# Spectrum, mix and inverse in one block, and other counts of unread products

### What is the reference?

```python
# x: (4, 128, 64, 64); T = 4096 tokens of 128 channels, all float32
x = x + conv_attention_7x7(group_norm(x))              # layer 0
t = to_tokens(x)
t = t + attn_ffn(ln(t))                                # layer 1: two layer norms around a small MLP
u = ln(t)
y = sum over i of weights[i] * (                       # weights: softmax and argmax of 4 options
        spectral(u[:T // frac_i], sigma, phi, Mpp[i], Mpm[i])   # rfft of 8192, 16 filters, irfft
        + sum over j < 3 of shift(u, j) @ M_u[i][j])
x = from_tokens(t + y)
```

### What does the change do?

1. The barriers between spectrum, mix and inverse go: one block, `mix_channels`, holds all three. Turn 0 waits for the copies of W by semaphore; the inverse waits for the scatters and for the gated table by semaphore. The spectrum and the inverse use the mix's PSUM banks (`ring`, `psX`, `psO`). The loads of `gi`, `res` and `f2g` are issued at the start of the spectrum.
2. Unread products of 352 columns: in the drain 6 are added, 40 become 70 and 60 become 34; in the mix head 8, 4, 4 and 4; ahead of the last outputs 42; between them and the inverse 34.
3. Turn 1 goes from ahead of the first product to behind the first bank, and its copy behind `begin`.
4. The last scatter is issued half by SyncE, half by ScalarE.
5. In VectorE's drain the first norm's statistics (`dve_fin2`) of strip A stand between `dve_mid4` and `dve_mid4c`; those of B keep their place.

```diff
@@ pe_drain
             for f in range(FT - DRAIN_LAG, FT):
                 pe_output(pe, C_, f)
+            pe_warm(pe, 6)
             pe_back(pe, B_, False)
-            pe_warm(pe, 40)
+            pe_warm(pe, 70)
             pe_back(pe, C_, False)
-            pe_warm(pe, 60)
+            pe_warm(pe, 34)
@@ dve_drain
             dve_mid4(v, mch, C_)
+            dve_fin2(v, fch, A_)
             dve_mid4c(v, mch, C_)
...
                 if k == B_:
                     dve_fin1(v, k)
                     dve_keep_x1b(v, C_)
-                for part in (dve_fin2, dve_fin2b, dve_fin3, dve_fin4, dve_fin4b, dve_fin5):
+                    dve_fin2(v, fch, k)
+                for part in (dve_fin2b, dve_fin3, dve_fin4, dve_fin4b, dve_fin5):
                     part(v, fch, k)
@@ channel_mix, now mix_channels: SyncE
             for blk in range(NMIX):
-                scatter(blk)
-            sp.wait_ge(table_in, 16)
-            sp.wait_ge(res_in, 32)
-            for n in range(2):
-                sp.wait_ge(yt_in[n], 16 * NMIX)
+                scatter(sp, blk, 0)
+                if blk < NMIX - 1:
+                    scatter(sp, blk, 1)
+            store(sp, 0)
+            sp.wait_ge(stored, 16 * 2 * NSTORE)
@@ TensorE
+            def unread(bank, n):
+                for _ in range(n):
+                    pe.matmul(bank[:, 0:SPARE], f1[:, 0, 0, :], f1[:, 0:4].rearrange("p t h c -> p (t h c)")[:, 0:SPARE],
+                              start=True, stop=True)
...
             def turn(blk):
-                if blk:
+                if blk == 0:
+                    pe.wait_ge(w_act, NG)
+                    pe.wait_ge(w_dve, NG)
+                else:
                     pe.wait_ge(x_lo, blk)
...
+            for w in range(NG):
+                transform(w)
+            unread(psO, 8)
             turn(0)
+            unread(psO, 4)
             inputs(0)
+            unread(psO, 4)
             rest(0)
-            turn(1)
+            unread(psO, 4)
             for blk in range(NMIX):
                 pe.wait_ge(x_hi, blk + 1)
                 pe.wait_ge(x_lo, blk + 1)
                 for w in range(NBANKS):
                     products(blk, w)
+                    if blk == 0 and w == 0:
+                        turn(1)
...
+            unread(psX, 42)
             outputs(NMIX - 1)
+            unread(psX, 34)
+            pe.wait_ge(o_copied, NMIX)
+            pe.wait_ge(f2_gated, len(GATES))
+            for n in range(2):
+                pe.wait_ge(yt_in[n], 16 * NMIX)
+            for g in range(NIG):
+                invert(g)
@@ ScalarE
+            for w in range(NG):
+                act.wait_ge(w_done, w + 1)
+                act.activation(out_part(0, w), in_part(0, w), ACT.Copy, scale=1.0 / (F_SCALE * U_SCALE)).then_inc(w_act, 1)
             turned(0)
             x_high(0)
             x_low(0)
-            turned(1)
             for blk in range(NMIX):
                 for w in range(NBANKS):
                     if w == d_banks[0]:
                         begin(blk)
+                        if blk == 0:
+                            turned(1)
...
             negate(NMIX - 1)
             copy_out(NMIX - 1)
-            act.wait_ge(f2_gated, len(GATES))
+            scatter(act, NMIX - 1, 1)
+            store(act, 1)
```

More of the change, by code:

```diff
@@ L1737, in dve @@
                                    op0=ALU.mult, op1=ALU.subtract).then_inc(S["done"], 1)
[L1740 to L1787, removed]
 POOL_BANKS = (1, 4, 7, 10, 12, 15)
@@ L1793, with mix_channels @@
 X_AT, REST_AT, LOW_AT, TURN_AT, NEGATE_AT, TURNED_AT, OUT_AT = 2, 6, 8, 11, 12, 13, 15
-def channel_mix(nc, keep, W, t_dram):
+def mix_channels(nc, keep, W, t_dram, out):
     with ExitStack() as ctx:
@@ L1828, in channel_mix, with out_part, in_part @@
         yt_in = [sem("yt_in0"), sem("yt_in1")]
+        w_done, w_act, w_dve = sem("w_done"), sem("w_act"), sem("w_dve")
+        inverted, added, stored = sem("inverted"), sem("added"), keep["out_stored"]
+        f1, u = keep["f1"], keep["u"]
+        H, SUB = TAU // 2, 4
+        NG = H // SUB
+        ps = [[ring[2 * n + h_][:].rearrange("p (s c) -> p s c", s=SUB) for h_ in range(2)] for n in range(2)]
+        res, yt = keep["res"], keep["yt"]
+        ISUB, NSTORE, HB = 8, 2, NBLK // 2
+        NIG = TAU // ISUB
+        ips = [t[:].rearrange("p (s c) -> p s c", s=ISUB) for t in ring + [psX, psO]]
+        def out_part(h, w):
+            per = SUB // 2
+            n = NBIN // 2 * h + per * w
+            return W[:].rearrange("c (q r n) f -> c n q r f", q=2, r=2)[:, n:n + per]
+        def in_part(h, w):
+            return ps[w % 2][h].rearrange("c (n q) (r f) -> c n q r f", q=2, r=2)
         by_pool = [w in POOL_BANKS for w in range(NBANKS)]
@@ L1871, in channel_mix, with scatter, store @@
         block = ctx.enter_context(nc.Block())
+        def scatter(eng, blk, r):
+            eng.wait_ge(o_copied, blk + 1)
+            fa = FBLK * blk
+            rows = yt[NFA * r + fa:NFA * r + fa + FBLK]
+            eng.dma_start(rows.rearrange("f (n q) e -> f n (q e)", q=2),
+                          Yi[blk % 2][:, r].rearrange("p q e -> p (q e)")).then_inc(yt_in[blk % 2], 16)
+        def store(eng, c):
+            flat, n = out.rearrange("e h w -> e (h w)"), HB // NSTORE
+            eng.wait_ge(added, NIG)
+            for h_ in range(2):
+                at = TAU * (HB * h_ + n * c)
+                eng.dma_start(flat[:, at:at + TAU * n],
+                              res[EH * h_:EH * h_ + EH, n * c:n * c + n, :].rearrange("e a t -> e (a t)")).then_inc(stored, 16)
         @block.sync
         def _(sp):
[L1875 to L1882, removed]
             sp.dma_start(gi[:], keep["gi_dram"]).then_inc(table_in, 16)
@@ L1889, in _, with transform, invert @@
             for blk in range(NMIX):
-                scatter(blk)
-            sp.wait_ge(table_in, 16)
-            sp.wait_ge(res_in, 32)
-            for n in range(2):
-                sp.wait_ge(yt_in[n], 16 * NMIX)
+                scatter(sp, blk, 0)
[3 more added lines that the diff above has]
+            sp.wait_ge(stored, 16 * 2 * NSTORE)
         @block.tensor
         def _(pe):
+            def transform(w):
+                if w >= 2:
+                    pe.wait_ge(w_act, w - 1)
+                    pe.wait_ge(w_dve, w - 1)
+                for s in range(SUB):
+                    t = SUB * w + s
+                    for m, (hf, hu) in enumerate(((0, 0), (1, 0), (0, 1))):
+                        for h_ in range(2):
+                            rows = slice(64 * h_, 64 * h_ + 64)
+                            mm = pe.matmul(ps[w % 2][h_][:, s, :], u[rows, t, P * hu:P * hu + P], f1[rows, t, hf, :],
+                                           start=(m == 0), stop=(m == 2))
+                mm.then_inc(w_done, 1)
+            def unread(bank, n):
+                for _ in range(n):
+                    pe.matmul(bank[:, 0:SPARE], f1[:, 0, 0, :], f1[:, 0:4].rearrange("p t h c -> p (t h c)")[:, 0:SPARE],
+                              start=True, stop=True)
+            def invert(g):
+                for s in range(ISUB):
+                    t = ISUB * g + s
+                    for h_ in range(2):
+                        mm = pe.matmul(ips[g][EH * h_:EH * h_ + EH, s, 0:HB], yt[:, t, :], f2g[:, t, HB * h_:HB * h_ + HB],
+                                       start=True, stop=True)
+                mm.then_inc(inverted, 1)
             def turn(blk):
-                if blk:
+                if blk == 0:
+                    pe.wait_ge(w_act, NG)
+                    pe.wait_ge(w_dve, NG)
+                else:
                     pe.wait_ge(x_lo, blk)
@@ L2114, in _ @@
             v.tensor_scalar(minus_hi[:], keep["ident"][:], -1.0 / X_SCALE, None, ALU.mult).then_inc(table_made, 1)
+            for w in range(NG):
+                v.wait_ge(w_done, w + 1)
+                v.tensor_scalar(out_part(1, w), in_part(1, w), 1.0 / (F_SCALE * U_SCALE), None, ALU.mult).then_inc(w_dve, 1)
             count = 0
@@ L2123, in _ @@
             merge(NMIX - 1)
+            v.wait_ge(res_in, 32)
+            for g in range(NIG):
+                part = res[:, :, ISUB * g:ISUB * g + ISUB].rearrange("e a t -> e t a")
+                v.wait_ge(inverted, g + 1)
+                v.tensor_tensor(part, ips[g][:, :, 0:HB], part, ALU.add).then_inc(added, 1)
         @block.gpsimd
@@ L2157, in _ @@
                     pool.tensor_tensor(s[:, 0, :], s[:, 0, :], s[:, 1, :], ALU.add).then_inc(p_summed, 1)
[L2160 to L2208, removed]
 def program(nc, x, wq, wk, wv, rel_h, rel_w, theta, phi_ffn, w1, b1, w2, b2, g1, be1, g2, be2,
@@ L2261, in program @@
         with nc.sbuf_tensor("s_W", [P, 2 * TAU, NFA], F32) as W:
-            spectrum(nc, keep["f1"], keep["u"], W)
-            channel_mix(nc, keep, W, t_dram)
-        inverse(nc, keep, out)
+            mix_channels(nc, keep, W, t_dram, out)
```

### What did one profiled run look like?

How to read it: one execution, slowest core, us unless ns; L and a number is a source line. 1 busy time by engine, 2 the same in 40 slices (tenths; PEclk the granted TensorE clock), 3 DMA queues, 4 the chain that set the end, 5 groups by cost and what they waited for, 6 DMA issues and landing times. The chain is left out here.

```text
span 874.3 us, 26002 instructions; the slowest of 8 cores (858.2 to 874.3 us)
## 1 busy us (share of the span) xinstructions
PE 753.4 (86%) x10273; PEld 651.1 (74%) x10320; DVE 630.2 (72%) x2160; ACT 510.0 (58%) x1210; POOL 500.5 (57%) x621
## 2 busy tenths in 40 slices
PE   1887999899899998998989897899899988989844
PEld 0656757679688786887878795688888888888834
DVE  5865474264575774757747877289999999999962
ACT  3474454583764837648477531277787776777630
POOL 4347443523456346463562233059999999999960
PEclk9998979799999999999999998899999999999986
DMA  6860400000001010010000301230000000000002
GB/s 181 187 153 16 54 2 14 1 3 13 2 2 32 3 31 2 2 32 2 18 5 2 79 9 31 62 120 9 8 11 11 8 9 14 8 9 11 12 10 52
DMA packets 43997, 26.86 MB, mean 31 GB/s; under 512 B 31236, under 2 KB 40596, under 8 KB 43284
## 3 DMA queue, kind: packets, MB, share of 16 engines
q1 hardware_dynamic: 40596, 24.27, 12.0%
q10 hardware_dynamic: 3280, 0.93, 0.6%
HBM read 18.31 MB, written 4.00 MB: 26 GB/s over the span
## 5 line engine op out<-in xcount | busy, mean ns | idle before, releaser
L2095 DVE SCALAR_TENSOR_TENSOR cm_A<-cm_ring,s_V,cm_A 128x256 f32<-128x256 f32 x336 | 160.4, 477 | 0.7
L2095 DVE SCALAR_TENSOR_TENSOR cm_B<-cm_ring,s_V,cm_B 128x256 f32<-128x256 f32 x320 | 152.6, 477 | 0.0
L876 DVE CUSTOM_DVE_ANT_0 st_Sm<-st_psS,k_mask 128x196 f32<-128x196 f32 x256 | 76.9, 356 | 85.9 <-PE st_psS L539 78.7
L2151 POOL TENSOR_TENSOR cm_PA<-cm_PA,cm_ZA 128x512 f32<-128x512 f32 x80 | 102.1, 1277 | 47.0 <-ACT cm_ZB L2032 47.0
L637 PE MATMUL st_psF<-k_w2T,st_h 128*128 128x128 f32 x896 | 117.3, 277 | 10.2 <-ACT st_h L778 4.5
L755 ACT COPY st_PT<-st_psT 98x512 f32<-98x512 f32 x128 | 74.7, 584 | 72.8 <-PE st_psT L556 72.7
L1944 PE MATMUL cm_ring<-s_mhl,cm_X1hi 128*128 128x128 f16 (+1 forms) x1152 | 102.6, 218 | 14.8 <-DVE cm_B L2095 13.7
L637 PEld LDWEIGHTS st_psF<-k_w2T,st_h 128*128 128x128 f32 x896 | 112.9, 192 | 2.9 <-DVE st_late L951 0.9
L1944 PE MATMUL cm_ring<-s_mhl,cm_X0hi 128*128 128x128 f16 (+1 forms) x1152 | 102.8, 219 | 12.1 <-DVE cm_B L2095 11.2
L2032 ACT ACTIVATE cm_ZA<-cm_ring,s_V 128x256 f32<-128x256 f32 x160 | 76.0, 475 | 48.3 <-PE cm_ring L1944 48.3
L1944 PEld LDWEIGHTS cm_ring<-s_mhl,cm_X1hi 128*128 128x128 f16 x1152 | 85.8, 98 | 23.5 <-DVE cm_B L2095 22.3
(11 more groups left out here) (356 smaller groups left out, 1562.6 us busy)
## 6 DMA issues: line engine op xcount, KB each, us to landing
pr_x<-in_x_dram SPq DMA_DIRECT2D x4, 512.0 KB, 7.7
st_strip<-in_x_dram SPq DMA_DIRECT2D x8, 256.0 KB, 3.1
st_h<-in_L_ffn_M_phi_plus_dram SPq DMA_DIRECT2D x16, 128.0 KB, 3.4
st_h<-n_L_ffn_M_phi_minus_dram SPq DMA_DIRECT2D x16, 128.0 KB, 3.8
s_f<-table_f SPq DMA_DIRECT2D x1, 2048.0 KB, 13.2
s_f2g<-table_f SPq DMA_DIRECT2D x1, 2048.0 KB, 12.2
s_yt<-cm_Yi SPq DMA_DIRECT2D x32, 64.0 KB
u_dram<-st_uhl SPq DMA_DIRECT2D x40, 32.0 KB
```

The source lines that it names most:

```text
L876: ins = v.tensor_tensor_reduce(Sm[s][:, j, :], psS[j][:, 0:KEYS], pers["mask"][:], -1.0, 3.0e38, ALU.add, ALU.min, nmax[s][:, j:j + 1])
L2095: v.scalar_tensor_tensor(out=sums(s), in0=term(z, i), scalar=value, in1=so_far, op0=ALU.mult, op1=ALU.add).then_inc(d_summed, 1)
L2151: pool.tensor_tensor(s[:], s[:], z[:], ALU.add).then_inc(p_summed, 1)
```

### How long did it take before?

| | |
|---|---|
| Time, median of 3 runs (lowest to highest) | 880.66 us (872.16 to 893.19) |
| The profiled execution's own time | 876.13 us |
| Span of its slowest core, core 6 (all cores: 858.2 to 874.3) | 874.3 us |
| TensorE matmul busy, core 6 | 753.4 us (86%) |
| VectorE busy | 630.2 us (72%) |
| ScalarE busy | 510.0 us (58%) |
| GpSimd busy | 500.5 us (57%) |
| DMA, 16 engines | 26.86 MB |
| Core 6: mean granted TensorE clock (other cores 0.966 to 0.977) | 0.958 |

### What happened to the run time?

Faster: a run takes 1.3% less time than it did.

The kernel after takes 861.0 us (median), the kernel before 876.4 us in the same rounds; the ratio of the two is 0.9865 with a 95% interval of 0.9829 to 0.9901, which is 11.8 us less (8.7 to 15.0). That is faster, and within 2%. The few executions in which one die ran at a lower clock are left out of the ratio.

The account below looks back on a forecast made before the run. Where the change acts, it took nothing as throughput-bound: three short stretches are chains of hand-overs. Drain 6.2, mix head about 2.5 and tail 6 us sum to 14.7, from 876.1 to about 861.5 us; predicted 862, range 853 to 872.

Parts of the forecast that it names:

- The sum: Whole kernel: drain's end, mix head and tail together save 14.7 us, from 876.1 us to about 861.5.
- the tail: From the last scatter through outputs and inverse to the kernel's end: the end comes 6 us earlier.
- the drain's figure: Drain's end: with 70 and 34 unread products filling the whole wait, the spectrum starts 6.2 us earlier.
- half of the 60 ran at half clock: Drain's end before the change: 60 unread products last 11.11 us, half of them at half clock.
- The step that failed: VectorE's drain: statistics moved up take 1.3 us and a 1.47 us wait, counted as nothing since 70 products set the last turn.
- The forecast start of the spectrum: Drain's end: 34 products end at about 549 us, so the spectrum starts 6.2 us ahead of 555.8.
- The mix head: Before the mix's first product: one barrier gone (0.7 us), the clock held and a turn moved save about 2.5 us.
- the start of the inverse: Tail: the 34 products end near 853.5 us, past the scatter's landing; before, the inverse started at 856.44.
- the outputs: Tail: last outputs run at full clock, saving 1 us.
- The inverse itself: Tail: it takes 7.5 us at full clock instead of 10.38 with its first half at half clock.
- The rival: Mix: added TensorE activity lowers the clock, 20 us at half clock cost about 18, giving 879 us; slower by over 2% 0.06.

### Why was the prediction right, and where it was not?

**The sum.** The prediction was 862 us, faster by some 15 us, likeliest within 2%. Measured were 861.0 us, a ratio of 0.9865 (0.9829 to 0.9901), which is 11.8 us less. Stage by stage the change takes 12.7 us off (medians of eight cores from the drain's last output product to the last addition), where the sum of the prediction had 14.7. That the time came so near is in part luck: the tail was put 2 us too high, and the drain's figure came out right with a part of it earned by what the prediction had counted for nothing.

**The main cause** is the count of unread products at the drain's end: 4.5 of the 12.7 us by itself, the largest single part. Before, 60 of them ran 11.1 us on TensorE, while the last stores' packets were over 5.8 us ahead of the spectrum. The barrier waits for TensorE as for the stores, so the unread products had become the last to arrive. The kernel before with the new counts alone (6, 70, 34) took 20.1 us from the last output product to the spectrum instead of 24.6, and its time was 0.9908 of before (0.9866 to 0.9951). The prediction read this right from two rows, the products' end and the silence of the DMA engines. It misread one thing beside it, that half of the 60 ran at half clock. On that core the granted clock was 0.50 only up to 548.5 us, so 14 of the 60 did, in 4.1 of the 11.1 us; the sum does not use this.

**The step that failed: that the norm's statistics, moved up in VectorE's drain, count for nothing.** The prediction gave the counts all 6.2 us, since the 70 products would set the last turn. The stretch did shrink by 6.0 us, but the counts alone give 4.5, and the statistics 1.5 on top; with the old counts (0, 40, 60) and the statistics moved, the stretch is 21.8 us, 2.8 less than before. VectorE's chain ended in the last strip's stores. With the counts alone the last packet still came 19.1 us after the last output product (19.2 before), and the spectrum 0.9 us behind it. With the statistics moved as well it came at 17.0. The forecast start of the spectrum, 6.2 us ahead of 555.8, lay before the end of the very packets that the prediction had seen move up to 550 us. Of the two parts of the change in the drain only the shorter chain of VectorE moved those packets. The argument was half true: with 60 instead of 70 products ahead of the last turn the stretch is 17.5 us instead of 18.6, so the 70 do swallow 1.1 us of what the statistics bring. What the prediction missed is that the last stores depend on VectorE's data too, and not on the turn alone.

**The mix head** was put at 2.5 us and gave 2.7 (1.95 up to the mix's first product, 0.75 in the mix). The cause was partly another. It was to come from the barrier gone, one turn moved behind the first bank, and the clock held by the products in between. With the mix's unread products left out of the kernel after, the head still takes 12.2 us (14.35 before, 12.4 after), with the input products at 1.16 us. So the unread products save nothing ahead of the first product. Nor does the joined block give all: with the drain's new counts alone the head is 13.75 us, and 13.1 on three cores whose input products ran at full clock. From there to 12.2 us, some 0.9, come with the joined block and the moved turn. The rest is a clock that no longer falls ahead of the input products, and how much of that each edit gives is not shown. What the unread products of the mix save is 1.25 us just behind its first product (270.75 against 269.5). There the clock otherwise falls on five of the eight cores, to 0.72 of full speed over 6 us on the core read.

**The tail** was put at 6 us and gave 4.0. The mis-sized term is the start of the inverse. The prediction let it come at the end of the 34 products, 5.2 us behind the outputs, past the landing of the scatter. It is the landing that ends last: 6.3 us from issue to the inverse's first product, when the 34 had been done for 1.7 us. The wait went from 7.6 to 7.0 us, no more. The inverse itself went as forecast, from 11.05 to 8.4 us, 2.65 where 2.9 was expected, and the outputs 0.75 where 1.0 was. Without the unread products the kernel after has 8.6 for the outputs and 9.9 for the inverse. They give 2.45 of the 4.0 us (0.75 + 0.2 + 1.5). Of the other 1.55, 0.4 are in the wait for the scatter, where the joined block and the split scatter were not told apart. The remaining 1.15 us are in the inverse (11.05 against 9.9 without unread products), and they are not shown to be the change's: this stretch goes by where the clock comes back, and it took 9.8 to 11.3 us on the cores of the kernel before with new drain counts alone, whose tail is the old one.

On the core read without them, the granted clock was 0.50 (1.2 GHz) over the 8 us between the last outputs and the inverse, in which TensorE was busy 1.2 us; with them it was 1.00 (2.4 GHz) up to the inverse. The Trainium skill, in TensorE: Matmul & The Clock Gate (What's actually happening), says that the throttled clock is the default and that activity of the array releases it. The trace agrees: products that nobody reads held it.

The last scatter was issued by two engines, each 0.55 to 0.60 us instead of 1.15 for both on one. The Trainium skill, in DMA: Bandwidth & Descriptors (Issuing engines are not separate DMA queues), says that issuing from several engines only saves the time on the sequencer. The trace agrees so far as it goes: issue to use went from 6.8 to 6.3 us.

**The rival** was that the added activity brings a lower clock in the mix, for 879 us. It did not: the mix takes 269.5 us on each of the eight cores against 270.0 to 271.5 before, and the mean granted clock of the cores rose from 0.958 to 0.977 up to 0.985 to 0.996.

### What carries over to other kernels?

Unread products that keep the clock up are an instruction stream like any other: they hold the next turn, and the barrier, when they outlast the wait that they fill. Count them against the last landing and against the data that the next real product waits for, and count again after every change that shortens the chain beside them: here the shorter chain of VectorE made 70 too many at once. And hold the start that you forecast against the last packet of the stores: if it lies ahead of that packet, say what moves the packet. When the end of a wait is a DMA's, filling it buys clock for what follows, and no earlier start.

### What did the runs show of the hardware that was not expected?

The scatter of 128 KB inside SBUF took 6.3 us from its issue to the first product that reads it. The DMA engines were then busy 0.11 to 0.30 over some 4 us, and from their last packets to that product 1.6 us went by. With both halves issued by one engine, before, it was 6.8 us.

In the fourth group of the spectrum, after its first three products, TensorE stood still for 1.30 us on core 0 and 1.03 us on core 3 of the kernel after, waiting for nothing that the profile shows, while core 1 ran through. The stretch from the spectrum's first product to the mix's was 13.7 and 13.4 us there instead of 12.4. Three more such heads (13.3 to 13.6 us instead of 12.2) stand among the cores of the other kernels with the joined block, and no such stall on the sixteen cores of the two kernels with separate blocks. That is while the loads of the residual and of the inverse's table are under way, which now start with the spectrum; whether they are the cause was not tried.
